# Adaptive-norm layer on one core: two pairs of heads taken tile by tile in turn, values for four heads at once, plain transpositions of normalised probabilities, a signal per sum

## Chip, cores and metric

The kernel runs on one core of one Trainium2 chip. The metric is the device time of one execution in microseconds (us), lower is better. Everything is float32 except two small constant matrices.

## The reference

Two sequences (b = 0, 1) of T = 512 tokens, width 256, 16 heads of 16. After a modulated layer norm comes an attention whose heads are mixed twice, on the logits and on the probabilities, then a projection, a second norm, and a feed-forward part with eight experts and a shared one. What matters here is the attention:

```python
def _cross_head_proj(inputs, qw1, qw2, kw1, kw2, qdd, kdd):
    h_q = jnp.einsum('bnts,btin->btsi', inputs, qw1)          # two mixed maps, i = 0, 1
    out = inputs + jnp.einsum('btsi,btin->bnts', h_q, qw2)
    h_k = jnp.einsum('bnts,bsin->btsi', inputs, kw1)
    out = out + jnp.einsum('btsi,bsin->bnts', h_k, kw2)
    out = out + inputs * jnp.transpose(qdd, (0, 2, 1))[:, :, :, None]
    out = out + inputs * jnp.transpose(kdd, (0, 2, 1))[:, :, None, :]
    return out
logits = jnp.einsum('bnth,bnsh->bnts', q, k)
logits = _cross_head_proj(logits, pre_qw1, ..., pre_kdd)
logits = jnp.where(mask, logits, jnp.finfo(jnp.float32).min)   # causal
probs = jax.nn.softmax(logits, axis=-1)
probs = _cross_head_proj(probs, post_qw1, ..., post_kdd)
o = jnp.einsum('bnts,bnsh->bnth', probs, v)
```

## The kernel before

It is written engine by engine: each engine's instructions stand in the order of the code, and semaphores are counted. The attention of a batch runs over 8 pairs of heads (`q`) and, in each, over 4 tiles of 128 queries (`t`); `u` counts these 32 steps, `U = 32 b + u`. Tile `t` sees the `t + 1` key tiles up to its own, so step `t` works on rows of 128, 256, 384 or 512 columns. Eight steps (two pairs, one `g`) are called a **group** here. In step `u`:

- **ScalarE** writes for each of the two heads a weighted copy of the mixed map `HQ` into a PSUM bank and another one into `ZT` (`products`, L639 and L641); it does this one step ahead, for `u + 1`. There are two banks per head, taken in turn.
- **TensorE** adds query times key (L1221, two heads side by side in two row groups of 32) and the key-side mixed maps (L1229: `HK` times a diagonal matrix `DG` of weights, `4 (t + 1)` products of 128 x 128 in a step). `QCg` and `KCg` are copies of rows of `QC` and `KC` that DMAs fetched.
- **GpSimd** sets the upper triangle of the diagonal block in `ZT` (`masked_terms`, L482), and makes the diagonals `DG` of the next pair (L463).
- **VectorE** (`logits`, L891) adds bank and `ZT` into `XH` with the row minimum, and so frees the bank; ScalarE takes the exponential in place with its row sum (L652); VectorE inverts the sum (L901).
- GpSimd makes from the inverted sum the weights `w1r` (L471, 4 numbers a row) and two diagonal matrices `RD` (L474).
- **VectorE** adds the two query-side sums `Hp` of both heads (`query_sums`, L912, four instructions on `XH` and `Hp`, both in SBUF), a step later.
- Five steps later TensorE transposes and normalises in one go, as a product of `XH` and `RD` (`transposes`, L1241) into bank 4 or 5; here the step's number `s` is a key tile, of which `4 - s` query tiles are transposed. ScalarE copies the bank (L661), VectorE adds the two key-side sums `Hk` (`key_sums`, L924, four instructions, one input in PSUM). Each of the two banks is used again as soon as copy and sums have read it.
- Six steps later TensorE multiplies the copies with the values, two heads side by side in two column groups (`values`, L1254); every eight steps the outputs of four heads are copied, transposed and added up (L667, L1262, L933, L934).

The signals `hp_added` and `hk_added` count one for both sums of a head. The second head's first sum waits for the first head's last one: `after(dve, hp_added, 2 * U + j)`, likewise `hk_added`. VectorE's order in a step is: inverted sums of `u - 1`, `logits(u)`, `key_sums(u - 5)`, `query_sums(u - 1)`. ScalarE's: `products(u + 1)`, copy of the transposed, exponentials.

## Time and profile before

| | |
|---|---|
| time, median of 3 runs | 676.83 us (674.4 to 677.9) |
| the profiled execution | 674.0 us, of which the span from first to last instruction is 672.2 us |
| TensorE, matmuls busy | 590.7 us, 88% |
| VectorE busy | 490.0 us, 73% |
| ScalarE busy | 339.1 us, 50% |
| GpSimd busy | 221.5 us, 33% |

Busy shares are means over the whole span. The attention's two loops of 32 steps lie at about 102 to 283 us and 348 to 529 us; a step takes some 5 us there. A matmul of float32 stands in the trace as two records, a transposition as one; PE is the matmul side of TensorE and PEld its weight loads; DVE is VectorE, ACT is ScalarE, POOL is GpSimd.

### The profile page before, as it was taken

What the parts mean: (1) busy time and instruction counts of PE and PEld (TensorE: products, weight loads), DVE (VectorE), ACT (ScalarE), POOL (GpSimd) and SP (SyncE); (2) the same over time, 40 slices, a digit from 0 to 9 for tenths busy, and PEclk for the clock granted to TensorE, in tenths of its full rate; (3) what the DMA queues carried; (4) which work ended last, traced back from release to release, by engine and by line L of the source; (5) the groups of instructions that cost most, each with busy time, mean ns of one, the idle gap of its engine ahead of it and who ended that gap; (6) DMA issues with size and microseconds to landing.
All of it is one profiled execution on the core that took longest, in us unless ns stands there. A gap on an engine that the chain in (4) does not pass through costs nothing.

```text
span 672.2 us, 11500 instructions
## 1 busy us (share of the span) xinstructions
PE 590.7 (88%) x3660; PEld 443.2 (66%) x3660; DVE 490.0 (73%) x1269; ACT 339.1 (50%) x879; POOL 221.5 (33%) x418
## 2 busy tenths in 40 slices
PE   3999998899999998786988999999997785979990
PEld 1887667787777776465857877777876564646650
DVE  5444973889999999665757899999998547644434
ACT  2445628777678774210638678677772212223320
POOL 1000435544454444001535445444532002341104
PEclk9999998899999999899899999999997997789995
DMA  8200010000000000000023010000000420022214
GB/s 299 80 2 0 1 32 0 17 17 17 17 2 17 17 2 1 1 0 1 17 77 97 11 54 18 17 17 18 1 2 1 164 73 0 16 87 71 70 48 133
DMA packets 20475, 25.45 MB, mean 38 GB/s; under 512 B 3296, under 2 KB 16352, under 8 KB 20416
## 3 DMA queue, kind: packets, MB, share of 16 engines
q1 hardware_dynamic: 18928, 20.66, 10.0%
q0 software_dynamic: 1488, 4.07, 2.0%
q8 instruction: 30, 0.49, 0.3%
q14 instruction: 29, 0.24, 0.1%
HBM read 14.49 MB, written 6.03 MB: 31 GB/s over the span
## 4 chain that ended last, share of the span: by engine, by line
PE 70%; DVE 9%; ACT 8%; issue 5%; POOL 3%; DMA 2%; SPq 1%; POOLq 0%; DVEq 0%; ACTq 0%
PE bank L1229 20%; PE bank L1241 10%; PE bank L1221 6%; PE bank L1388 4%; PE bank L1254 3%; PE bank L1299 3%; PE bank L1304 3%; PE bank L1192 3%; PE bank L1181 2%; PE bank L1113 2%; PE bank L1404 2%; PE bank L1170 2%; PE bank L1122 2%; ACT bank L639 2%; ACT big L652 1%
## 5 line engine op out<-in xcount | busy, mean ns | idle before, releaser
L1229 PEld LDWEIGHTS bank<-DG,HK 128*128 128x128 f32 x1280 | 151.5, 196 | 28.4 <-issue 22.7
L1229 PE MATMUL bank<-DG,HK 128*128 128x128 f32 x1280 | 163.9, 284 | 0.0
L924 DVE SCALAR_TENSOR_TENSOR late<-bank,W,late 128x512 f32<-128x512 f32 (+3 forms) x256 | 129.0, 546 | 14.3 <-ACT PT L661 3.8
L463 POOL TENSOR_TENSOR DG<-ident,W 128x512 f32<-128x512 f32 x64 | 71.9, 1127 | 8.2 <-DVE big L834 8.2
L639 ACT ACTIVATE bank<-HQ,W 128x128 f32<-128x128 f32 (+3 forms) x128 | 61.8, 513 | 19.1 <-PE bank L1208 19.1
L471 POOL TENSOR_TENSOR w1r<-W,rsum 128x4 f32<-128x4 f32 x64 | 13.0, 203 | 169.5 <-DVE rsum L901 169.5
L912 DVE SCALAR_TENSOR_TENSOR early<-big,w1r,early 128x128 f32<-128x128 f32 (+3 forms) x128 | 66.2, 558 | 1.1
L661 ACT ACTIVATE PT<-bank 128x512 f32<-128x512 f32 (+1 forms) x64 | 31.1, 486 | 70.9 <-PE bank L1241 70.7
L1221 PE MATMUL bank<-KCg,QCg 32*128 32x128 f32 (+3 forms) x256 | 52.1, 481 | 11.2 <-ACT Y L641 7.7
L448 POOL COPY late<-big 128x256 f32<-128x256 f32 x8 | 4.7, 590 | 121.9 <-issue 62.5
L1221 PEld LDWEIGHTS bank<-KCg,QCg 32*128 32x128 f32 x256 | 19.8, 183 | 36.8 <-issue 36.1
L652 ACT ACTIVATE big<-big,rowmin 128x128 f32<-128x128 f32 (+3 forms) x64 | 35.3, 553 | 9.0 <-DVE rowmin L891 8.4
L1042 DVE SCALAR_TENSOR_TENSOR Y<-Y,bank 128x256 f32<-128x256 f32 x23 | 9.7, 420 | 38.5 <-ACT Y L713 38.5
L912 DVE SCALAR_TENSOR_TENSOR early<-X,w1r,early 128x128 f32<-128x128 f32 (+3 forms) x64 | 35.0, 588 | 0.0
L912 DVE SCALAR_TENSOR_TENSOR early<-late,w1r,early 128x128 f32<-128x128 f32 (+3 forms) x64 | 32.5, 550 | 1.1
L718 ACT ACTIVATE hT<-bank 128x256 f32<-128x256 f32 x23 | 8.8, 384 | 41.3 <-PE bank L1395 41.3
L661 ACT ACTIVATE big<-bank 128x384 f32<-128x384 f32 (+1 forms) x64 | 22.2, 373 | 14.7 <-PE bank L1241 13.8
L687 ACT ACTIVATE hT<-bank 128x256 f32<-128x256 f32 x8 | 3.1, 384 | 52.2 <-PE bank L1310 52.2
L641 ACT ACTIVATE X<-HQ,W 128x128 f32<-128x128 f32 (+1 forms) x64 | 28.5, 493 | 0.0
L953 DVE TENSOR_TENSOR ou<-bank,W 128x256 f32<-128x256 f32 x16 | 6.0, 420 | 30.8 <-PE bank L1304 30.8
L1388 PE MATMUL bank<-big,O 128*128 x60 | 28.2, 593 | 0.0
L1254 PE MATMUL bank<-PT,VK 128*32 128x512 f32 (+1 forms) x128 | 27.7, 512 | 0.0
(230 smaller groups left out, 1274.4 us busy)
## 6 DMA issues: line engine op xcount, KB each, us to landing
QCg<-QC SPq DMA_DIRECT2D x16, 128.0 KB, 2.2
KCg<-KC SPq DMA_DIRECT2D x16, 128.0 KB, 2.3
big<-in_gate_w SPq DMA_DIRECT2D x8, 256.0 KB, 3.8
big<-in_up_w SPq DMA_DIRECT2D x8, 256.0 KB, 3.9
big<-in_down_w SPq DMA_DIRECT2D x8, 256.0 KB, 4.7
slots_in<-late SPq DMA_DIRECT2D x1, 1920.0 KB, 11.4
DG<-slots_in POOLq DMA_DIRECT2D x15, 128.0 KB, 2.3
slots_out<-PT SPq DMA_DIRECT2D x15, 128.0 KB, 1.7
```

The lines of the kernel that those rows point to most:

```text
L463: pool.tensor_tensor(DG[:, q % 2, s, :, :, :], bc(bc(ident[:, :], 1, 2), 1, R), bc(w2, 3, P), ALU.mult).then_inc(pair_ready, 1)
L639: act.activation(bank[u % 2 * 2 + j][:, 0:P * (t + 1)], HQ[:, 0, TRI[t]:TRI[t + 1]], ACT.Copy, scale=weight(b * TI + t, 0, 2, 2 * q + j))
L641: ins = act.activation(ZT[u % 2][j][:, 0:P * (t + 1)], HQ[:, 1, TRI[t]:TRI[t + 1]], ACT.Copy, scale=weight(b * TI + t, 0, 3, 2 * q + j))
L652: act.activation(x, x, ACT.Exp, bias=rowmin[:, t, j:j + 1], scale=-1.0, accum_out=rowsum[:, t, j:j + 1]).then_inc(exp_done, 1)
L661: act.activation(PTS[u % 2][j][:, 0:P * (TI - s)], bank[4 + j][:, 0:P * (TI - s)], ACT.Copy).then_inc(pt_ready, 1)
L912: ins = dve.scalar_tensor_tensor(hp, XH[q % 2][j][:, TRI[t]:TRI[t + 1]], w1r[:, t, r, j:j + 1], hp, ALU.mult, ALU.add)
L924: ins = dve.scalar_tensor_tensor(hk, bank[4 + j][:, 0:P * (TI - s)], weight(b * TI + s, 3, r, 2 * q + j), hk, ALU.mult, ALU.add)
L1221: pe.matmul(bank[u % 2 * 2 + j][:, 0:P * (t + 1)], QCg[row:row + 32, P * t:P * (t + 1)], KCg[row:row + 32, 0:P * (t + 1)], start=False, st ...
L1229: mm = pe.matmul(bk[:, s * P:(s + 1) * P], HK[:, r, off:off + P], DG[:, p, s, r, j, :], start=False, stop=(s == t and r == R - 1), skip_gr ...
L1241: mm = pe.matmul(bank[4 + j][:, (t - s) * P:(t - s + 1) * P], XH[q % 2][j][:, TRI[t] + s * P:TRI[t] + (s + 1) * P], RD_T[q % 2][t][:, j, : ...
L1254: mm = pe.matmul(bank[6 + g % 2][col:col + 32, P * s:T], VK[:, s, 2 * q + j, :, :].rearrange("p u h -> p (u h)"), PTS[u % 2][j][:, 0:P * ( ...
L1388: mm = pe.matmul(bank[n % 2][:, :], src[:, c, :], w[:, c, :], start=(c == 0), stop=(c == KT - 1))
```

## The change

Step `u` now means pair `2 (u // 8) + u % 2` and tile `u // 2 % 4`: the two pairs of a group take turns at each tile. The transpositions run 8 steps behind. GpSimd multiplies `XH` itself with the inverted sums, in place (`normalised`), so that `w1r` and `RD` are gone, the query sums take the weights themselves, and the transposition is TensorE's transpose with the constant identity. The values of both pairs' tile (four heads, four column groups) are computed together at every odd step. Each sum gives a signal, and a sum waits for the one before the previous. `QC` and `KC` are read directly, without row copies. The first tile's diagonals are doubled (`DG0`). The loads of the first four experts stand together, and the value factors `VW` (L490) come after the loop.

```diff
-        T_LAG, K_LAG, V_LAG, O_LAG = 5, 5, 6, 7
+        T_LAG, O_LAG = 2 * TI, 2 * TI + 1
         def at(u):
-            return u % TI, u // TI
+            return u // 2 % TI, 2 * (u // (2 * TI)) + u % 2
...
-                def sum_weights(u):
+                def normalised(u):
                     pool.wait_ge(rsum_ready, U + 1)
-                    after(pool, hp_added, 2 * (U - TI) + 2)
-                    pool.tensor_tensor(w1r[:, t, :, :], weights_of(b * TI + t)[:, 2, 0:2, 2 * q:2 * q + 2],
-                                       bc(rsum[:, t, :], 1, R), ALU.mult).then_inc(w1r_ready, 1)
-                    after(pool, pt_mm, 2 * (U - 2 * TI) + 2)
-                    pool.tensor_tensor(RD_T[q % 2][t], bc(ident[:, :], 1, 2), bc(rsum[:, t, :], 2, P), ALU.mult).then_inc(rd_ready, 1)
+                    for j in range(2):
+                        x, i = XH[q % 2][j][:, TRI[t]:TRI[t + 1]], q % 2 * 2 + j
+                        pool.tensor_scalar(x, x, rsum[:, t, i:i + 1], None, ALU.mult).then_inc(normal_ready, 1)
...
                 def query_sums(u):
                     for j in range(2):
-                        after(dve, hp_added, 2 * U + j)
+                        dve.wait_ge(normal_ready, 2 * U + j + 1)
                         for r in range(R):
                             hp = Hp[:, r, TRI[t]:TRI[t + 1]]
-                            ins = dve.scalar_tensor_tensor(hp, XH..., w1r[:, t, r, j:j + 1], hp, ALU.mult, ALU.add)
-                        ins.then_inc(hp_added, 1)
+                            after(dve, hp_added, 4 * U + 2 * j + r - 1)
+                            dve.scalar_tensor_tensor(hp, XH..., weight(b * TI + t, 2, r, 2 * q + j), hp, ALU.mult, ALU.add).then_inc(hp_added, 1)
...
                 def transposes(u):
-                    pe.wait_ge(rd_ready, U - s + TI)
                     for j in range(2):
-                        after(pe, hk_added, 2 * (U - 1) + j + 1)
+                        pe.wait_ge(normal_ready, 2 * (U - 2 * s + 2 * TI - 2) + j + 1)
+                        after(pe, hk_added, 2 * (2 * (U - 1) + j + 1))
                         after(pe, pt_ready, 2 * (U - 1) + j + 1)
                         for t in range(s, TI):
-                            mm = pe.matmul(bank[4 + j]..., XH..., RD_T[q % 2][t][:, j, :], start=True, stop=True)
+                            mm = pe.transpose(bank[4 + j]..., XH..., ident[:, :])
...
-                def values(u):
+                def values(v):
+                    pe.wait_ge(pt_ready, 4 * v0 + 4)
+                    for i in range(4):
+                        mm = pe.matmul(bank[6 + g % 2][32 * i:32 * i + 32, P * s:T], VK[:, s, 4 * g + i, :, :]..., PTS[(2 * v0 + i // 2) % 3][i % 2]...,
+                                       start=(s == 0), stop=(s == TI - 1), tile_position=(0, 32 * i), skip_group_check=True)
```

On VectorE, a stretch of two steps in the middle of the loop. L891 (ISA) and after the change L872 are `logits`, L924 and L905 the key sums, L912 and L894 the query sums. Before:

```order
L901 RECIPROCAL rsum<-rowsum 128x2
L891 ISA X,rowmin<-bank,X 128x384
L891 ISA rowmin 128x1
L891 ISA late,rowmin<-bank,X 128x384
L891 ISA rowmin 128x1
L924 SCALAR_TENSOR_TENSOR late<-bank,W,late 128x384 x4
L912 SCALAR_TENSOR_TENSOR early<-X,w1r,early 128x256 x2
L912 SCALAR_TENSOR_TENSOR early<-late,w1r,early 128x256 x2
```

The same place after it, tile 2 of a group's first pair:

```order
L883 RECIPROCAL rsum<-rowsum 128x2
L905 SCALAR_TENSOR_TENSOR late<-bank,W,late 128x256 x4
L872 ISA X,rowmin<-bank,X 128x384
L872 ISA rowmin 128x1
L872 ISA late,rowmin<-bank,hT 128x384
L872 ISA rowmin 128x1
L894 SCALAR_TENSOR_TENSOR early<-big,W,early 128x256 x4
```

The key sums now stand ahead of `logits`, and the same number of sums is left.

On ScalarE, around the products of the first 512-column tile of a pair (`products`: L639 and L641 before, L621 and L623 after; copies of the transposed: L661, L643; exponentials: L652, L634). Before:

```order
L639 ACTIVATE bank<-HQ,W 128x512 x2
L641 ACTIVATE hT<-HQ,W 128x512
L641 ACTIVATE Y<-HQ,W 128x512
L661 ACTIVATE big<-bank 128x384 x2
L652 ACTIVATE big,rowsum<-big,rowmin 128x384 x2
```

After, the step of tile 2 of a group's second pair:

```order
L643 ACTIVATE big<-bank 128x256 x2
L621 ACTIVATE bank<-HQ,W 128x512 x2
L623 ACTIVATE X<-HQ,W 128x512
L623 ACTIVATE hT<-HQ,W 128x512
L634 ACTIVATE big,rowsum<-big,rowmin 128x384 x2
```

The copy of the transposed now comes ahead of the products instead of behind them.

## Rows read from the trace of the kernel before

**Rows 1.** Windows of one pair each: length, busy (x records) by engine, clock, DMA share, GB/s
```profile
184.67:204.99 20.32, 20.04 (x154) 15.57 (x153) 19.21 (x53) 14.96 (x40) 9.53 (x20) 1.00 0.06 15
204.99:225.72 20.73, 20.44 (x158) 15.92 (x157) 20.06 (x55) 15.32 (x41) 9.97 (x20) 1.00 0.06 15
```
**Rows 2.** The chain that ended last: start us, us, what (x records)
```profile
184.67 1.98 PE bank L1229 x16
186.65 1.79 PE bank L1241 x16
...
194.02 0.98 PE bank L1254 x4
195.01 1.06 PE bank L1221 x4
196.06 3.77 PE bank L1229 x32
```
**Rows 3.** Plain transpositions ahead of the second loop, in the chain and by line
```profile
326.15 2.18 PE bank L1170 x20
L1170 PE MATMUL bank<-ident,late 128*128 128x128 f32 x160 | 21.9, 300 | 3.6 <-DVE late L851 2.5 <-ACT mod L550 0.7 <-DVE late L856 0.4
```
**Rows 4.** VectorE's timeline: start us, us, engine, line, operation, tiles and shape, x instructions
```profile
193.59 0.61 DVE L912 SCALAR_TENSOR_TENSOR early<-late,w1r,early 128x128 f32<-128x128 f32 x2
197.44 0.87 DVE L912 SCALAR_TENSOR_TENSOR early<-X,w1r,early 128x256 f32<-128x256 f32 x2
198.35 0.88 DVE L912 SCALAR_TENSOR_TENSOR early<-late,w1r,early 128x256 f32<-128x256 f32 x2
200.79 1.85 DVE L924 SCALAR_TENSOR_TENSOR late<-bank,W,late 128x256 f32<-128x256 f32 x4
```
**Rows 5.** VectorE and ScalarE by shape, 184.67 to 225.53 us: x instructions | busy us, mean ns
```profile
L924 DVE SCALAR_TENSOR_TENSOR late<-bank,W,late 128x256 f32<-128x256 f32 x8 | 3.5, 478 | 0.3
L891 DVE CUSTOM_DVE_ANT_0 X<-bank,hT 128x512 f32<-128x512 f32 x1 | 0.7, 669 | 0.0
L891 DVE CUSTOM_DVE_ANT_0 big<-bank,X 128x128 f32<-128x128 f32 x2 | 0.5, 280 | 0.0
L933 DVE TENSOR_TENSOR O<-bank,DD 128x256 f32<-128x256 f32 x1 | 0.4, 418 | 0.0
L652 ACT ACTIVATE big<-big,rowmin 128x384 f32<-128x384 f32 x2 | 1.2, 608 | 0.1
```
**Rows 6.** GpSimd's timeline at three places: diagonals, mask, a copy of 512 columns
```profile
185.46 1.04 POOL L463 TENSOR_TENSOR DG<-ident,W 128x512 f32<-128x512 f32 x1
186.45 0.29 POOL L482 TENSOR_SCALAR_AFFINE_SELECT hT<-hT 128x128 f32<-128x128 f32 x1
68.27 0.60 POOL L453 COPY late<-big 128x512 f32<-128x512 f32 x1
```
**Rows 7.** VectorE and GpSimd where query sums and diagonals meet
```profile
121.66 2.53 DVE L912 SCALAR_TENSOR_TENSOR early<-X,w1r,early 128x512 f32<-128x512 f32 x2
122.15 1.49 POOL L463 TENSOR_TENSOR DG<-ident,W 128x512 f32<-128x512 f32 x1
```
**Rows 8.** ScalarE's timeline in the step that makes the products of a 512-column tile
```profile
190.94 1.28 ACT L639 ACTIVATE bank<-HQ,W 128x512 f32<-128x512 f32 x2
192.17 0.71 ACT L641 ACTIVATE hT<-HQ,W 128x512 f32<-128x512 f32 x1
193.39 0.47 ACT L661 ACTIVATE big<-bank 128x384 f32<-128x384 f32 x1
```
**Rows 9.** VectorE's first and fifth `logits` and last key sum in the first batch's loop
```profile
104.76 0.29 DVE L891 CUSTOM_DVE_ANT_0 X<-bank,X 128x128 f32<-128x128 f32 x1 [3.96 <-PE bank L1229]
121.25 0.27 DVE L891 CUSTOM_DVE_ANT_0 big<-bank,X 128x128 f32<-128x128 f32 x1
280.62 0.61 DVE L924 SCALAR_TENSOR_TENSOR late<-bank,W,late 128x128 f32<-128x128 f32 x2 [0.18 <-ACT big L661]
```
**Rows 10.** A window of 2 us at the loop's end, columns as in the first group
```profile
274.00:276.00 2.00, 2.00 (x8) 1.43 (x10) 1.14 (x2) 0.92 (x2) 0.00 (x0) 0.52 0.00 0
```

More of the change, by code:

```diff
@@ L187, in adaln_layer @@
         OT = spare(T)
+        DG0 = [DG[:, :, 0, :, :, :], spare(2 * R * 2 * P).rearrange("p (a r j c) -> p a r j c", a=2, r=R, j=2)]
         assert cut[0] <= E * EW
@@ L493, in _ @@
                 pool.wait_ge(k_ready, (b + 1) * 2 * TI)
-                for s in range(TI):
-                    diagonals(0, s)
+                for u in range(2):
+                    diagonals(u)
                 masked_terms(0)
                 for u in range(STEPS + 1):
-                    t, q = at(u)
                     if u >= 1:
-                        sum_weights(u - 1)
-                    if q + 1 < PAIRS:
-                        diagonals(q + 1, t)
+                        normalised(u - 1)
+                    if u + 2 < STEPS:
+                        diagonals(u + 2)
                     if u + 1 < STEPS:
                         masked_terms(u + 1)
-                    if STEPS - TI < u <= STEPS:
-                        for i in range(2):
-                            value_factors(2 * (u - STEPS + TI - 1) + i)
+                for i in range(TI * R):
+                    value_factors(i)
             for t in range(NT):
@@ L670, in _ @@
                 products(1)
-                for u in range(STEPS + V_LAG + 1):
-                    t, q = at(u)
+                for u in range(STEPS + O_LAG):
+                    if u >= O_LAG and (u - O_LAG) % (2 * TI) == 2 * TI - 1:
+                        own_copied((u - O_LAG) // (2 * TI))
+                    if T_LAG <= u < STEPS + T_LAG:
+                        transposed(u - T_LAG)
                     if 1 <= u and u + 1 < STEPS:
                         products(u + 1)
-                    if 0 <= u - T_LAG < STEPS:
-                        transposed(u - T_LAG)
                     if u < STEPS:
                         exponentials(u)
-                    if u - V_LAG >= 0 and (u - V_LAG) % (2 * TI) == 2 * TI - 1:
-                        own_copied((u - V_LAG) // (2 * TI))
                 for i in range(TI + 2):
@@ L920, in key_sums @@
                         dve.wait_ge(pt_ready, 2 * U + j + 1)
-                        after(dve, hk_added, 2 * U + j)
                         for r in range(R):
                             hk = Hk[:, r, TRK[s]:TRK[s + 1]]
-                            ins = dve.scalar_tensor_tensor(hk, bank[4 + j][:, 0:P * (TI - s)], weight(b * TI + s, 3, r, 2 * q + j), hk, ALU.mult, ALU.add)
-                        ins.then_inc(hk_added, 1)
+                            after(dve, hk_added, 4 * U + 2 * j + r - 1)
+                            dve.scalar_tensor_tensor(hk, bank[4 + j][:, 0:P * (TI - s)], weight(b * TI + s, 3, r, 2 * q + j), hk, ALU.mult, ALU.add).then_inc(hk_added, 1)
                 def own_outputs(g):
@@ L1220, in logits @@
                         row = 64 * p + 32 * j
[L1221 removed]
+                        pe.matmul(bank[u % 2 * 2 + j][:, 0:P * (t + 1)], QC[row:row + 32, g, P * t:P * (t + 1)], KC[row:row + 32, g, 0:P * (t + 1)],
                                   start=False, stop=False, tile_position=(row, 0), skip_group_check=True)
[L1223 removed]
+                    pe.wait_ge(pair_ready, U + 1)
                     for j in range(2):
@@ L1228, in logits @@
                                 off = TRK[s] + P * (t - s)
-                                mm = pe.matmul(bk[:, s * P:(s + 1) * P], HK[:, r, off:off + P], DG[:, p, s, r, j, :], start=False, stop=(s == t and r == R - 1), skip_group_check=True)
+                                mm = pe.matmul(bk[:, s * P:(s + 1) * P], HK[:, r, off:off + P], diagonal(q, s)[:, r, j, :], start=False, stop=(s == t and r == R - 1), skip_group_check=True)
                         mm.then_inc(logit_mm, 1)
```

130 lines of the change are left out of this document (53 added, 77 removed).

## Prediction

> **What bounds it now.** I read the windows of two neighbouring pairs first [rows 1]. The reader is to see two engines near their end at once: of 20.32 and 20.73 us TensorE is busy for 20.04 and 20.44, VectorE for 19.21 and 20.06; ScalarE (15) and GpSimd (10) have slack, and the clock is full. The two windows together are a group of eight steps, 41.0 us. Then the chain that ended last [rows 2]: it stays on TensorE nearly throughout. So TensorE is the bound today, and the question is what stands right behind it.
>
> TensorE's bill per pair from the same chain [rows 2], where x counts records and a float32 product is two of them: 40 products of L1229 are 80 records, 16 of which take 1.98 us and 32 take 3.77, so about 9.6 us; 20 of L1241 are 40 records at 1.79/16 = 0.112 us, 4.5 us; the four steps of L1221 about 3.0 us (1.06 at 512 columns); the four of L1254 about 2.7 us (0.98 at 512 columns). With half of the output transposes that is 20.1 us, what [rows 1] shows.
>
> VectorE's bill needs start-to-start times, since its instructions overlap. A row of two less one length [rows 4, 5]: 0.88 - 0.48 = 0.40 us at 256 columns; at 128, two lengths of about 0.345 in 0.61, 0.265; by the same slope 0.53 at 384 and 0.67 at 512. Four sums at each width are 7.46 us per pair, query and key sums together 14.9. To that come the minima (0.28 us at 128 columns to 0.67 at 512 [rows 5], each less about 0.07 of overlap: 0.41, 0.67, 0.94 and 1.28 for two heads, 3.3 in all), four reciprocals (0.3), and the waits between one head's sums and the next's: 198.35 - 197.44 = 0.91 us, less 2 x 0.40, is 0.11 for a query sum; 1.85 - 0.478 - 3 x 0.40 = 0.17 for a key sum [rows 4, 5]. I take 0.29 us a step. A group is 2 x (14.9 + 3.3 + 0.3) + 8 x 0.29 + 0.84 (outputs, two of 0.42 [rows 5]) = 37.0 + 2.3 + 0.84 = 40.2 us of 41.0. VectorE follows TensorE by 0.8 us.
>
> **The change, part by part.**
> - *Plain transposition.* Twenty records of the transpositions at L1170 take 2.18 us, 0.109 each, and there are 160 records for 160 transpositions [rows 3]. So a transposition is one record and L1241 costs half: 4.5 to 2.2 us per pair.
> - *Four heads at once.* Two heads' four records of 512 columns take 0.98 us [rows 2]; 512 columns in four passes one behind another would be 4 x 512/128 x 0.109 = 1.7 us, so the two column groups run beside each other. Four groups are not in the trace: bounds are 0.98 (all beside each other) and 1.96. I take the lower end plus 0.1, since the nearest row shows two at no loss. Saves 1.2 us per pair.
> - TensorE then needs 20.1 - 2.3 - 1.2 = 16.6 us per pair, 33.3 per group: it stops being the bound.
> - *A signal per sum.* A sum waits for the last but one, which ended about when the last began. The 2.3 us per group go. Bounds: all or nothing of it; I take all, as the two sums of one head, with no wait on each other, show 0.40 and not 0.51.
> - *Query sums on normalised rows.* Same instruction, same shapes: nothing on VectorE. Its group is then 37.0 + 0.84 = 37.9 us, if nothing waits.
> - *Normalising on GpSimd.* Removed: `w1r` 0.2 and `RD` 0.6 us a step. Added: two one-input operations over 128 (t + 1) columns. Not in the trace with a per-row factor: below, the mask (0.29 at 128) and the copy (0.60 at 512) [rows 6], above, the two-input diagonals (1.04 at 512). I take the copy's, being one-input too. Both heads: 0.6, 0.8, 1.0, 1.2 us, 3.6 per pair against 3.2 before. GpSimd's group stays at 21 us. Cover: the query sums of `u - 1` stand behind key sums and minima of step `u`, 2.3 to 3.1 us, and normalising plus the diagonals ahead of the masks end after 1.6 to 2.3 us.
> - *Contention.* The query sums have both inputs in SBUF. Where they met the diagonals, two took 2.53 us, where 0.75 + 0.67 = 1.42 are due, and the diagonals 1.49 and not 1.04 [rows 6, 7]: they exclude each other. Key sums and minima, with one input in PSUM, show their usual lengths beside GpSimd. The GPSIMD Engine Reference of the Trainium skill, in its table of SBUF interfaces, names this contention for Vector instructions with two SBUF inputs; the trace agrees. In the middle the diagonals are over before the query sums start; in the first group, without key sums in front, they are not.
> - *Row copies gone, QC read directly:* their DMAs were hidden, as was SP's queue; value factors behind the loop (8 x 0.65 us) lie under the drain; expert loads gathered early meet no reader until the experts. Nothing, and nothing lost with this cover while the drain is over 6 us. In the other direction, no cover is removed.
> - *Order on ScalarE: a new wait.* Products of `u + 1` now stand behind the copies of the transposed. At 512 columns products take 1.28 + 0.6 + 0.6 = 2.45 us [rows 8], TensorE then needs 1.06 + 3.77 = 4.83 us [rows 2], and the second head is ready only at the end. For tile 3 of the first pair: ScalarE begins the step before it 0.8 us ahead of VectorE (the second head's exponential, 0.61 us at 384 columns [rows 5], and the read of its sum end some 0.8 us after the minima, while VectorE has 1.6 us of query sums), so ready at -0.8 + 0.77 (copies) + 2.45 + 4.83 = 7.25 us; VectorE asks at 4.75 (its step) + 1.06 (key sums) + 0.64 = 6.45. It waits 0.8 us. For tile 3 of the second pair TensorE is busy till then and needs 0.22 + 4.83 more: another 0.55. The other steps come out with 0.2 us or more to spare except one 0.1. Sum 1.5 us per group, so 39.4 against 41.0.
> - *Ramp.* First minimum to the fifth (tile 0 of the next pair) is 121.25 - 104.76 = 16.5 us for four steps without transposed work [rows 9]. Now eight steps run so: 31 us (a bit under 2 x 16.5, the table load falls once).
> - *Drain.* Behind the last minimum stand the query sums of two steps and eight steps of key sums: 2.7 + 2.7 + 0.1 + 12.3 = 17.8 us, plus waits of the loop bank, copy, sum, bank. Per head that loop is 4 x 0.109 + 0.6 + 0.3 at 512 (the copy is 0.47 at 384 columns [rows 8]) (level with two sums, 1.33), 0.2 us over them at 128: 1.9 us in all. At half clock 3.5 more; before, the granted clock here was 0.52 in one window [rows 10], behind a pause of TensorE. I take 3.5 us. Together 21.2.
>
> **Sum.** Before, first minimum to end of the last key sum is 281.2 - 104.8 = 176.5 us [rows 9]. After: 31 + 3 x 39.4 + 21.2 = 170.4. That is 6.1 us a batch, 12 for two. TensorE comes out of a thin drain and may run the following stage's first matmuls at 1.2 GHz: I give back 1. So 11 us: 674.0 of the profiled execution becomes 663; it lay 2.8 below the median of the runs, 676.8, which becomes **665.8, say 665**.
>
> **Rivals.**
> 1. *All waits hidden* (chance 0.20). ScalarE and TensorE run ahead more than I allow. Group 37.9, ramp 29, drain 19.5: 29 + 113.7 + 19.5 = 162.2, 28 us off: 648. For it: TensorE has 4.6 us of slack per group; against: two PSUM banks per head let it run only so far.
> 2. *GpSimd blocks the query sums; slower* (0.15). If a per-row factor costs as two inputs, 2.1 us at tile 3 and 1.7 at tile 2: then diagonals end at 3.15 us against sums starting at 2.45 (0.7 lost at the last step), 0.3 and 0.1 at others, 1.1 per group, and 4 in the ramp: 7.3 a batch, 680. From 1.2 us per 512-column operation on it is slower than before; at 2.0 us the eight losses (5.05 - 2.45 = 2.6 at worst) add to 8 per group, 30 a batch and more: 725. Against: the copy's 0.60.
> 3. *The clock falls inside the loop* (0.12). At tiles 0 and 1 TensorE has 5.6 us of work in 10 us of VectorE's. A stretch of about 3.4 us at 1.2 GHz per group costs 1.7 us of TensorE; if it lands ahead of tile 3 it adds to the wait there: 3 x 1.7 x 2 = 10 us, 675, no change. For it: the half clock in [rows 10]. Against: pauses here should be under 2 us.
> 4. *The signals give nothing* (0.06): 2.3 us stay in each group, 14 us in all, 679. VectorE: DVE Perf Modes of the Trainium skill, section on the DRAIN, measures copies with a signal after each as equal to copies without, "the semaphore costs nothing extra here"; by that the edit is worth nothing. The rows speak against it: 0.51 across heads, 0.40 within [rows 4].
>
> That the transpositions or four heads save nothing on TensorE hardly matters: 33.3 us would become 40 at worst, again today's time.
>
> **Numbers.** Forecast family (655 to 673) 0.47. A measurement of this kernel tells 0.5%, 3.4 us, from no change. Faster: 0.47 + 0.20 + 0.02 of rival 3 = 0.69. Same: most of rivals 3 and 4 = 0.14. Slower: 0.17. Range 648 (rival 1) to 681 (rival 2 at the two-input price).
>
> **What would show it.** L1219 (transposes) with 320 records and not 640; L1230 at four records of 512 for about 1 us; in the middle windows TensorE about 33 us busy of 39 and VectorE about 37; VectorE's idle time in front of L872 waiting for L1207 at 512 columns, 0.5 to 0.8 us each; GpSimd's L458 at 0.60 us for 512 columns; query sums at 0.75 us beside it; a drain of 21 us. The forecast is wrong if VectorE is busy for less than 90% of a middle window, if the query sums lengthen in the middle, or if the clock leaves full there.

## The result: slower

The changed kernel takes 694.73 us (median of 4 runs, 692.3 to 698.9); the kernel before, run beside it, 677.37 us (674.4 to 678.7). The ratio is 1.028, 95% interval 1.025 to 1.031. Predicted were 665 us, faster.

| | before | after |
|---|---|---|
| span of the profiled execution | 672.2 us | 692.3 us |
| TensorE, matmuls busy | 590.7, 88% | 573.7, 83% |
| VectorE busy | 490.0, 73% | 507.9, 73% |
| GpSimd busy | 221.5, 33% | 327.5, 47% |
| granted TensorE clock, mean | 0.949 | 0.883 |

TensorE got less to do, as foreseen. VectorE got more, which nothing in the change asks for, and GpSimd 106 us more. The windows of the second and third group, in the columns of [rows 1], with two rows of the list of waits (engine, tile, line, who was waited for, us in total, times, longest):

```profile
142.80:184.00 41.20, 36.18 (x268) 26.78 (x268) 40.82 (x105) 29.80 (x81) 33.84 (x41) 0.96 0.00 1
184.00:226.80 42.80, 38.88 (x268) 29.41 (x268) 41.21 (x108) 30.00 (x81) 34.01 (x41) 0.88 0.01 2
PEld bank L1219 <- POOL late L458: 24.7, 20, 3.3
DVE late L872 <- PE bank L1207: 10.1, 19, 1.3
```

VectorE is busy for 40.8 us of 41.2, and has become the bound. The group that was to take 39.4 us takes as long as before, or longer.

**Why VectorE is longer.** GpSimd's normalising by shape in the changed kernel, then what took its place in two experiments (x instructions | busy us, mean ns | idle us before them, and whom they waited for most). The changed kernel:

```profile
L458 POOL TENSOR_SCALAR big<-big,rsum 128x512 f32<-128x512 f32 x16 | 24.8, 1563 | 4.8 <-DVE rsum L883 4.6
L458 POOL TENSOR_SCALAR big<-big,rsum 128x128 f32<-128x128 f32 x16 | 9.4, 602 | 9.9 <-DVE rsum L883 9.9
```

With an in-place copy, which leaves the normalising out (a_copy), and with a two-input multiply (a_tt):

```profile
L458 POOL COPY big<-big 128x512 f32<-128x512 f32 x16 | 9.4, 615 | 25.8 <-DVE rsum L883 25.8
```

```profile
L458 POOL TENSOR_TENSOR big<-big,rsum 128x512 f32<-128x512 f32 x16 | 16.3, 1042 | 15.2 <-DVE rsum L883 15.2
```

The one-input instruction with a factor costs 1.56 us at 512 columns. That is 2.5 times the copy by which it was priced, and more than the two-input one that was to be the upper end. What that does, on GpSimd and VectorE at the seam of two groups (compare [rows 7]):

```profile
181.56 3.10 POOL L458 TENSOR_SCALAR big<-big,rsum 128x512 f32<-128x512 f32 x2
184.63 1.44 POOL L449 TENSOR_TENSOR DG<-ident,W 128x512 f32<-128x512 f32 x1
...
184.43 3.58 DVE L894 SCALAR_TENSOR_TENSOR early<-big,W,early 128x512 f32<-128x512 f32 x4
```

Normalising ends 3.1 us after it began, so the diagonals behind it start at 184.63, when the query sums are running. Four of these take 3.58 us; four at 0.67 start to start are 2.75. Over a batch the lengths of the 128 query sums add to 85.5 us, before 72.1; the key sums, with one input in PSUM, keep theirs (68.9, before 69.8). Mostly it is the two-input diagonals that collide. Beside L458 alone it matters when a 512-column sum begins: from 0.5 us into L458 on it stays at 0.74 us, while the two sums that began 0.1 us into it took 1.13.

**Where the loop's time went.** I cut each batch's loop at VectorE's ninth, 17th and 25th pair of minima, and behind the fourth group at the point where the next minima would stand. In the changed kernel the key sums stand ahead of the minima, so its fourth group ends with the key sums of one more step. us, both batches where they differ by over 0.3:

| | 1st group | 2nd | 3rd | 4th | behind it | loop |
|---|---|---|---|---|---|---|
| before | 38.9 / 37.6 | 40.9 | 41.0 | 40.9 | 14.8 / 15.2 | 176.5 / 175.4 |
| predicted | 31 | 39.4 | 39.4 | 39.4 | 21.2 | 170.4 |
| after | 36.5 / 34.6 | 41.2 | 42.8 | 42.9 / 41.1 | 21.5 | 185.0 / 181.2 |

For the row after, these are VectorE's first, ninth and last `logits`, the key sums with which the fourth group ends, the query sums behind them, and the last key sums, which end at 291.26 (compare [rows 9]):

```profile
106.30 0.29 DVE L872 CUSTOM_DVE_ANT_0 X<-bank,X 128x128 f32<-128x128 f32 x1 [4.01 <-PE bank L1207]
142.84 0.28 DVE L872 CUSTOM_DVE_ANT_0 X<-bank,X 128x128 f32<-128x128 f32 x1
262.63 0.67 DVE L872 CUSTOM_DVE_ANT_0 big<-bank,Y 128x512 f32<-128x512 f32 x1
267.01 2.71 DVE L905 SCALAR_TENSOR_TENSOR late<-bank,W,late 128x512 f32<-128x512 f32 x4
269.63 3.85 DVE L894 SCALAR_TENSOR_TENSOR early<-big,W,early 128x512 f32<-128x512 f32 x4
290.13 1.13 DVE L905 SCALAR_TENSOR_TENSOR late<-bank,W,late 128x128 f32<-128x128 f32 x4 [0.37 <-ACT big L643]
```

The two loops are 14.3 us longer, of the span's 20.1. The rest, 1.5 ahead of the first loop, 2.3 between them and 2.0 behind, lies in code that the change hardly touches; it varies by 1 to 3 us among all kernels profiled here, and I do not explain it. Behind the fourth group everything runs at the lower TensorE clock. Before the change [rows 10] shows that clock too, but for some 3.5 us: from 266.5 to 281.2 us the mean was 0.88. The changed kernel:

```profile
269.60:291.30 21.70, 13.96 (x62) 5.49 (x60) 17.48 (x35) 5.68 (x14) 6.67 (x9) 0.50 0.00 0
```

0.50 is 1.2 GHz. The clock fell while TensorE waited 2.4 us for GpSimd's L458:

```profile
268.81 1.11 PE L1219 MATMUL bank<-ident,big 128*128 128x128 f32 x4 [2.40 <-POOL big L458]
```

### The profile page after: what moved, and what is told of

It is laid out like the page before. It is cut to its first block, busy times and chain, and to the rows that moved or that the text cites. A ratio compares the mean times of both kernels' runs of the same rounds, so it can differ in the third digit from the quotient of the medians.

```text
span 692.3 us, 10819 instructions
## 1 busy us (share of the span) xinstructions
PE 573.7 (83%) x3340; PEld 414.3 (60%) x3340; DVE 507.9 (73%) x1269; ACT 337.9 (49%) x879; POOL 327.5 (47%) x418
## 4 chain that ended last, share of the span: by engine, by line
PE 54%; POOL 15%; issue 12%; DVE 11%; ACT 4%; DMA 2%; SPq 1%; POOLq 0%; DVEq 0%; ACTq 0%
PE bank L1207 12%; PE bank L1219 5%; PE bank L1364 4%; POOL big L458 4%; PE bank L1199 4%; PE bank L1230 3%; PE bank L1275 3%; PE bank L1280 3%; PE bank L1172 2%; POOL late L458 2%; PE bank L1161 2%; PE bank L1093 2%; PE bank L1380 2%; PE bank L1150 2%; PE bank L1102 2%
## 5 line engine op out<-in xcount | busy, mean ns | idle before, releaser
L1207 PE MATMUL bank<-DG,HK 128*128 128x128 f32 x1024 | 139.1, 289 | 0.0
L1207 PEld LDWEIGHTS bank<-DG,HK 128*128 128x128 f32 x1024 | 128.4, 202 | 14.9 <-issue 12.4
L905 DVE SCALAR_TENSOR_TENSOR late<-bank,W,late 128x512 f32<-128x512 f32 (+3 forms) x256 | 122.8, 538 | 9.2 <-ACT PT L643 5.6
L458 POOL TENSOR_SCALAR big<-big,rsum 128x128 f32<-128x128 f32 (+3 forms) x64 | 68.6, 1083 | 24.9 <-DVE rsum L883 24.7
L894 DVE SCALAR_TENSOR_TENSOR early<-big,W,early 128x128 f32<-128x128 f32 (+3 forms) x128 | 78.0, 669 | 0.0
L621 ACT ACTIVATE bank<-HQ,W 128x128 f32<-128x128 f32 (+3 forms) x128 | 62.3, 522 | 19.1 <-PE bank L1188 19.1
L1199 PE MATMUL bank<-KC,QC 32*128 32x128 f32 (+3 forms) x256 | 54.7, 505 | 6.7 <-ACT hT L623 6.7
L634 ACT ACTIVATE big<-big,rowmin 128x128 f32<-128x128 f32 (+3 forms) x64 | 35.5, 554 | 44.5 <-DVE rowmin L872 44.0
L1219 PE MATMUL bank<-ident,big 128*128 128x128 f32 x160 | 33.1, 329 | 26.5 <-POOL big L458 19.1
L458 POOL TENSOR_SCALAR X<-X,rsum 128x128 f32<-128x128 f32 (+3 forms) x32 | 34.6, 1083 | 40.1 <-DVE rsum L883 39.4
L1207 PEld LDWEIGHTS bank<-big,HK 128*128 128x128 f32 x256 | 37.6, 216 | 14.7 <-issue 11.8
L1207 PE MATMUL bank<-big,HK 128*128 128x128 f32 x256 | 46.4, 316 | 0.0
L643 ACT ACTIVATE PT<-bank 128x512 f32<-128x512 f32 (+3 forms) x86 | 33.3, 425 | 23.2 <-PE bank L1219 23.1
L1219 PEld LDWEIGHTS bank<-ident,big 128*128 128x128 f32 x160 | 21.4, 166 | 35.7 <-POOL big L458 23.4
L894 DVE SCALAR_TENSOR_TENSOR early<-X,W,early 128x128 f32<-128x128 f32 (+3 forms) x64 | 41.0, 680 | 0.6 <-POOL X L458 0.5
L894 DVE SCALAR_TENSOR_TENSOR early<-late,W,early 128x128 f32<-128x128 f32 (+3 forms) x64 | 40.1, 665 | 0.0
L634 ACT ACTIVATE X<-X,rowmin 128x128 f32<-128x128 f32 (+3 forms) x32 | 18.0, 562 | 37.5 <-DVE rowmin L872 37.4
L458 POOL TENSOR_SCALAR late<-late,rsum 128x128 f32<-128x128 f32 (+3 forms) x32 | 34.7, 1083 | 0.0
## 6 DMA issues: line engine op xcount, KB each, us to landing
slots_in<-late SPq DMA_DIRECT2D x1, 1920.0 KB, 11.8
```

Source lines behind the costliest of these rows:

```text
L458: pool.tensor_scalar(x, x, rsum[:, t, i:i + 1], None, ALU.mult).then_inc(normal_ready, 1)
L621: act.activation(bank[u % 2 * 2 + j][:, 0:P * (t + 1)], HQ[:, 0, TRI[t]:TRI[t + 1]], ACT.Copy, scale=weight(b * TI + t, 0, 2, 2 * q + j))
L634: act.activation(x, x, ACT.Exp, bias=rowmin[:, t, i:i + 1], scale=-1.0, accum_out=rowsum[:, t, i:i + 1]).then_inc(exp_done, 1)
L643: act.activation(PTS[U % 3][j][:, 0:P * (TI - s)], bank[4 + j][:, 0:P * (TI - s)], ACT.Copy).then_inc(pt_ready, 1)
L894: dve.scalar_tensor_tensor(hp, XH[q % 2][j][:, TRI[t]:TRI[t + 1]], weight(b * TI + t, 2, r, 2 * q + j), hp, ALU.mult, ALU.add).then_inc(hp ...
L905: dve.scalar_tensor_tensor(hk, bank[4 + j][:, 0:P * (TI - s)], weight(b * TI + s, 3, r, 2 * q + j), hk, ALU.mult, ALU.add).then_inc(hk_add ...
```

## Experiments

Two theories at the start. **G**: GpSimd's price. **O**: the order of the steps, by pairs in turn with its lag of eight, costs more than the old one, by its long end at a low clock or in its queues. Kernels named a_ start from the changed kernel, those named b_ from the one before; in the b_ kernels that normalise on GpSimd, L473 is the normalising and L464 the diagonals. The kernel before, run beside each set, had medians of 675.5 to 676.9 us.

| | median us (range) | ratio to before, 95% |
|---|---|---|
| a_copy | 684.3 (683.1 to 685.7) | 1.012 (1.010 to 1.014) |
| a_tt | 689.4 (684.8 to 690.6) | 1.018 (1.013 to 1.022) |
| a_dg | 691.5 (689.8 to 692.9) | 1.023 (1.020 to 1.025) |
| a_rd | 698.8 (695.7 to 699.4) | 1.031 (1.028 to 1.034) |
| b_sig | 676.1 (674.2 to 677.5) | 0.999 (0.997 to 1.001) |
| b_norm | 699.6 (698.3 to 701.3) | 1.034 (1.031 to 1.037) |
| b_sn | 683.0 (682.0 to 685.4) | 1.008 (1.005 to 1.011) |
| a_warm4 | 692.3 (689.9 to 696.5) | 1.023 (1.018 to 1.028) |
| a_vl | 700.3 (698.3 to 701.9) | 1.036 (1.033 to 1.040) |
| a_act | 735.6 (734.8 to 736.3) | 1.088 (1.086 to 1.091) |
| a_vlat | 735.1 (731.8 to 736.6) | 1.087 (1.083 to 1.091) |
| b_snt | 671.2 (670.8 to 672.8) | 0.993 (0.990 to 0.995) |
| a_warmall | 693.8 (692.1 to 699.4) | 1.030 (1.024 to 1.035) |
| b_snti | 712.6 (710.6 to 713.2) | 1.054 (1.050 to 1.057) |
| b_sntd | **662.3** (660.9 to 663.2) | 0.980 (0.977 to 0.984) |
| a_imm | 694.5 (one run) | |
| b_lag7 | 685.2 (683.5 to 686.0) | 1.013 (1.009 to 1.016) |
| b_vf | 664.6 (663.0 to 665.7) | 0.982 (0.978 to 0.985) |

### GpSimd's part, in the changed kernel

```diff
 a_copy, a_tt, a_imm: the normalising (a_copy and a_imm leave it out, their results are not normalised)
-pool.tensor_scalar(x, x, rsum[:, t, i:i + 1], None, ALU.mult)
+pool.tensor_copy(x, x)                                                              # a_copy
+pool.tensor_tensor(x, x, rsum[:, t, i:i + 1].broadcast_to([P, P * (t + 1)]), ALU.mult)  # a_tt
+pool.tensor_scalar(x, x, 1.0, None, ALU.mult)                                       # a_imm
 a_dg: GpSimd's order
-normalised(u - 1); diagonals(u + 2); masked_terms(u + 1)
+diagonals(u + 2); normalised(u - 1); masked_terms(u + 1)
 a_rd: normalising undone, as before the change
-pool.tensor_scalar(x, x, rsum[:, t, i:i + 1], None, ALU.mult)
+pool.tensor_tensor(w1r[:, t, :, js], weights..., bc(rsum[:, t, js], 1, R), ALU.mult)
+pool.tensor_tensor(RD_T[q % 2][t], bc(ident[:, :], 1, 2), bc(rsum[:, t, js], 2, P), ALU.mult)
-mm = pe.transpose(bank[4 + j]..., XH..., ident[:, :])
+mm = pe.matmul(bank[4 + j]..., XH..., RD_T[q % 2][t][:, j, :], start=True, stop=True)
```

> The changed kernel with the multiplication by the inverted sums left out: GpSimd copies each row block onto itself instead, so the probabilities stay unnormalised. Theory G (the per-row multiplication on GpSimd, 1.56 us at 512 columns, is what went wrong: it pushes the diagonals into the query sums and holds up the transpositions): the copy should take 0.60 us at 512 columns, the query sums' total length should fall from 86 to about 74 us a batch, and the time should be 664 to 674 us. Rival O (the order by pairs in turn, the lag of eight steps and the long drain are the cause): 688 us or more, with the query sums short again. Rival T (the clock, because TensorE has less to do): at or above 690, with the granted clock at or below 0.89.

> The changed kernel with the per-row factor given as a second tensor input that repeats along the row (two-input multiplication) instead of a per-row scalar. Estimate from the diagonals' 1.04 us for 512 columns: 0.5 us less per operation at 512 columns, 0.2 less at 128. But with two inputs in SBUF it may itself exclude the query sums, where the per-row form did not (0.74 us beside it). Theory G: 680 to 690 us. Rival O: 692 to 697.

> The changed kernel with GpSimd's order in a step changed: the diagonals first, then the normalising, then the masks. The normalising keeps its 1.56 us. Theory G with the collision as its main part: the two-input diagonals no longer meet the query sums, the sums' total length falls from 86 to about 75 us a batch, time 676 to 686 us. If instead the lateness of the normalised rows is the main part (transpositions waiting for GpSimd), it stays at 690 to 697. Rival O: 692 to 697.

> The changed kernel with the normalising undone: GpSimd makes the small weights and the diagonal matrices of the inverted sums as before, TensorE transposes by a product with them (two records each, 640 in all); order by pairs in turn, values for four heads and a signal per sum stay. Theory G: 664 to 676 us, TensorE busy for about 38 us of a 39 to 40 us group. Rival O: 688 us or more. Rival T: lower than the changed kernel by the clock alone, with the clock back at 0.94.

> The changed kernel with the normalising as a multiplication by the constant 1.0 in place of the per-row inverted sum, same instruction otherwise; it leaves the normalisation out. If the factor per row is what makes the instruction 2.6 times the copy: 0.3 us at 128 and 0.6 at 512 columns, and a time near 684 us as with the copy. If the instruction itself is slow on GpSimd: 0.60 to 1.56 us as in the changed kernel, and 692 to 697 us.

The copy wins 10.4 us of the 17.4: its groups are 39.1 and 41.0 us and the query sums' lengths fall to 72.3. The two-input form wins 5.3. Diagonals first (a_dg) wins 3.2, but the query sums' lengths stay at 83.5: the diagonals then meet the sums of the step before. a_imm shows that the factor's kind matters little:

```profile
L458 POOL TENSOR_SCALAR big<-big 128x512 f32<-128x512 f32 x16 | 23.6, 1491 | 5.1 <-DVE rsum L883 5.1
```

Theory G holds for about 10 us in this order, and no more. a_rd has cheap GpSimd work and query sums of 72.0 us, the TensorE and GpSimd work of before but for the values, and is still slower than before by 22 us. In its second group TensorE is busy for 41.8 us of 42.7, and VectorE waits 3.1 us for its logits. So O must hold too.

### The same parts in the old order

```diff
 b_sig (L912, and likewise L924): a signal for each sum
-after(dve, hp_added, 2 * U + j)                 # once per head
+after(dve, hp_added, 4 * U + 2 * j + r - 1)     # ahead of each sum
 b_norm: normalised() in place of w1r and RD, pe.transpose in place of the product with RD
 b_sn: both.   b_snt: b_sn with the two-input multiply of a_tt
```

> The kernel before with one edit of the change alone: each sum gives its own signal and waits for the last but one. In the changed kernel a sum that so waits starts 0.39 to 0.40 us after the one before it at 256 columns, where 0.51 stood before. If the wait on the previous sum is what costs 0.11 to 0.18 us, the same shows here, VectorE's work per group of eight steps goes from 40.2 to about 38 us, and TensorE, at 40 us, holds the group at 40 to 41: 670 to 676 us, a gain of 1 to 6 us, mostly from the drain and the ramp. If a signal costs nothing in itself, start-to-start stays at 0.51 and the time within 675 to 678.

> The kernel before with the normalising on GpSimd and the plain transpositions of the change, in the old order, pair by pair, with the old lags, signals and values. Theory G (GpSimd's 0.60 to 1.56 us per normalising is what made the change slower): here too the query sums wait for it or collide with the diagonals, about 10 us over the two batches, and the time is 682 to 692 us. Theory O (the order by pairs in turn, with its lag of eight steps, is what made it slower): TensorE's 2.2 us per pair show as a gain up to VectorE's 40.2 us per group, and the time is 668 to 677 us.

> The kernel before with normalising on GpSimd, plain transpositions and a signal per sum: what of the change is left when the order of the steps stays pair by pair. Theory O: VectorE's 38 us per group and TensorE's 35.5 now both lie under the 41.0 of before, 655 to 670 us. Theory G: no better than 677, since GpSimd's 8.7 us of normalising and 4.2 us of diagonals per pair collide with the query sums as they do in the changed kernel.

> The kernel before, in its order pair by pair, with a signal per sum, plain transpositions, and the normalising as a two-input multiply. The query sums, 84 us per batch with the normalising by a per-row factor, should fall to 73 to 75, VectorE's group from 42.3 to 39.5 or 40, and the ramp and drain stay: 666 to 674 us, faster than both kernels. Rival: no gain on the 683.0 of the per-row form, since the two-input multiply itself keeps VectorE off its SBUF operands: 680 to 686 us.

b_sig changes nothing although VectorE is busy for less (483.2 us, before 490.0), since TensorE still holds the group at 40.9 us. b_norm makes VectorE the bound, with a group of 45.1 us. b_sn adds to that the signals of b_sig, and now they are worth 16.5 us: the group falls to 42.3. b_snt wins 11.8 us more by the form of one GpSimd instruction. In b_sn the query sums' lengths are 84 us, so theory G was seen here as well. Here L473 alone lengthens a sum too: the second head's L473 and the first head's sums both follow the first head's L473, so they begin together, and the first sum takes 1.17 us and not 0.74 (1.83 for two, where 1.42 are due):

```profile
210.91 1.56 POOL L473 TENSOR_SCALAR late<-late,rsum 128x512 f32<-128x512 f32 x1
210.97 1.83 DVE L911 SCALAR_TENSOR_TENSOR early<-X,W,early 128x512 f32<-128x512 f32 x2 [0.25 <-POOL X L473]
```

But b_sn holds all of the change except the order and what comes with it, and is 11.7 us faster than the changed kernel. Its groups are no shorter (42.3, 42.1, 41.6); behind the fourth it needs 15.2 us, and the changed kernel 21.5. The same comparison in the two-input form gives a larger figure: b_snt is 18.2 us faster than a_tt.

### The order: clock, queues, lag

```diff
 a_warm4: in 7 steps behind the loop, and a_warmall: also 10 in the first two steps of groups 2 to 4
+for i in range(4):
+    pe.matmul(<free bank>[:, 0:P], ident[:, :], ident[:, :], start=True, stop=True)
 a_vl: values(v) behind the transposition of the next step, outputs one step later
 a_act: ScalarE's order
-transposed(u - T_LAG); products(u + 1); exponentials(u)
+products(u + 1); transposed(u - T_LAG); exponentials(u)
 a_vlat: a_vl, a_act and a_tt together
 b_snti: b_snt with the change's order in a step: key_sums before logits on VectorE,
         transposed before products on ScalarE, transposes before logits on TensorE
```

> The changed kernel with four more 128 x 128 products of the identity (float32, eight records, about 0.9 us at full clock) into a free bank in each of seven steps of the drain, results not used. Theory T (TensorE's half clock in the drain, 30 us of 1.2 GHz in either batch, is a cause of the drain's 28.6 us): the granted clock stays full there, the drain falls to 25 us or under, and the stage behind it begins faster; 686 to 690 us in place of 694.7. Rival (the drain is VectorE's sums and the loop of two banks): 693 to 700 us, though the clock is full.

> The changed kernel with products of the identity into free banks, results not used: ten per step in the first two steps of groups 2, 3 and 4 of the loop (about 2.3 us each at full clock) and four in each of seven steps of the drain. Theory T (the clock inside the loop and in the drain costs 5 us or more over the two batches): 684 to 690 us, with the granted clock above 0.95 in the loop. Rival (VectorE is full where the clock falls, so that only the drain gains): 690 to 696 us.

> The changed kernel with the values one step later: TensorE takes them behind the transposition of the next step, not directly behind that of their own. In the changed kernel's drain the chain goes from a transposition over its copy (0.60 us) to the values (1.94 us at half clock) and only then to the next transposition. Theory V (the values, right behind their own transposition, hold up TensorE's queue): the drain of 28.6 us falls by about the copy and values of four pairs of steps, less what VectorE's sums cover, to 24 to 26 us, and the loop's groups by 0 to 1 us; 684 to 691 us. Rival (VectorE's sums and the clock set the drain): 692 to 697 us.

> The changed kernel with ScalarE's products of the next step ahead of the copies of the transposed, as before the change. The prediction charged 1.5 us per group to the order it undoes. If that term is right: 3 to 8 us less over the two batches, 687 to 692 us. Rival: the copies, now behind 2.45 us of products, free the banks and feed the key sums later and take the gain back; 693 to 700 us.

> The changed kernel with three edits: values one step later, ScalarE's products ahead of the copies, and the normalising as a two-input multiply (1.04 us at 512 columns in place of 1.56, and the query sums' lengths at 74 and not 86 us per batch). If the three costs lie one behind another the gains add up to 12 to 18 us: 677 to 683 us. If they hide one another: 684 to 689 us, no better than the two-input multiply alone, 689.4.

> The kernel before, pair by pair, with signals, plain transpositions and two-input normalising (671.2 us), and now with the change's order inside a step: key sums ahead of the minima on VectorE, copies ahead of the products on ScalarE, transpositions ahead of the logits on TensorE. If the order inside a step is what costs the changed kernel its 12 us: 676 us or more. If it is the pairing and the lag: 668 to 674 us.

*Clock.* a_warmall raises the mean granted clock from 0.883 to 0.930, and the stretch behind the fourth group falls from 21.5 to 18.4 and 20.2 us. The median is 0.9 us lower, less than its runs differ. a_warm4: 2.5 us. In the second group VectorE is full while TensorE is slow. In the third it is not quite, it waits up to 0.76 us for the logits:

```profile
196.55 0.42 DVE L872 CUSTOM_DVE_ANT_0 late<-bank,hT 128x256 f32<-128x256 f32 x1 [0.76 <-PE bank L1207]
```

But with the clock there at 0.96 in place of 0.88, a_warmall's third group is still 42.8 us, and its second 41.0. So the clock in the middle is worth next to nothing.

*Values.* My theory V fell: a_vl is 5.5 us slower than the changed kernel. The stretch at the end was shorter in one batch only (21.0 and 18.5), and the second group went from 41.2 to 44.1.

*ScalarE.* Undoing the order that the prediction charged with 1.5 us per group costs 41 us. ScalarE's timeline of a_act:

```profile
200.66 0.39 ACT L634 ACTIVATE big<-big,rowmin 128x128 f32<-128x128 f32 x1
200.95 0.19 ACT L634 ACTIVATION_READ_ACCUMULATOR big<-big,rowmin 128x1 f32 x1
201.05 0.86 ACT L621 ACTIVATE bank<-HQ,W 128x256 f32<-128x256 f32 x2
201.84 0.49 ACT L623 ACTIVATE Y<-HQ,W 128x256 f32<-128x256 f32 x1
202.24 0.49 ACT L623 ACTIVATE big<-HQ,W 128x256 f32<-128x256 f32 x1
202.64 0.84 ACT L643 ACTIVATE big<-bank 128x384 f32<-128x384 f32 x2
205.77 0.51 ACT L634 ACTIVATE X<-X,rowmin 128x256 f32<-128x256 f32 x1 [2.29 <-DVE rowmin L872]
```

and VectorE's of the same place:

```profile
203.14 2.19 DVE L905 SCALAR_TENSOR_TENSOR late<-bank,W,late 128x384 f32<-128x384 f32 x4 [1.64 <-ACT big L643]
205.25 0.41 DVE L872 CUSTOM_DVE_ANT_0 X<-bank,X 128x256 f32<-128x256 f32 x1
```

As the change puts key sums ahead of the minima, the copies that they wait for stand in a ring: minima, exponentials, products, copies, key sums, next minima. With the products in it the ring is longer than VectorE's work. VectorE waits 1.64 us for the copy, then ScalarE 2.29 us for VectorE. So the change's order on ScalarE goes with its order on VectorE and can't be undone alone. a_vlat, in which I hoped to add three gains, is no faster than a_act: VectorE waits 58 us for ScalarE's copies. b_snti shows the other side: brought into the old order with its lag of five, the change's order in a step costs 41.4 us. It swaps on three engines at once, so what each swap costs is not shown. The waits point to TensorE, whose transpositions now stand ahead of the logits and wait for rows that are just being normalised (its weight loads 50 us in all, in b_snt 9), and VectorE waits for the logits:

```profile
PEld bank L1238 <- POOL big L473: 25.8, 21, 3.1
DVE big L890 <- PE bank L1226: 17.4, 19, 1.8
```

*Lag and diagonals.* The last three, from b_snt:

```diff
 b_sntd: b_snt, with GpSimd's diagonals of tile 0 moved from the step of tile 0 to that of tile 1
-if q + 1 < PAIRS:
-    diagonals(q + 1, t)
+if q + 1 < PAIRS and t > 0:
+    for s in ((0, 1) if t == 1 else (t,)):
+        diagonals(q + 1, s)
 b_lag7: b_sntd with another lag
-T_LAG, K_LAG, V_LAG, O_LAG = 5, 5, 6, 7
+T_LAG, K_LAG, V_LAG, O_LAG = 7, 7, 8, 9
 b_vf: b_sntd with the eight value factors behind the loop
```

> As the 671.2 us kernel, with one edit on GpSimd: the diagonals of tile 0 are made one step later, together with those of tile 1, so that none follow the 512-column normalising. In the 671.2 us kernel only the query sums of 512 columns meet the diagonals there, 1.53 us in place of 0.74. If that is all: query sums' lengths 80.3 to 73 or 74 us per batch, VectorE's group 40.7 to 38 or 39.5, and 658 to 667 us. Rival: TensorE or ScalarE holds the group at 40.7, 669 to 673 us.

> The 662.3 us kernel (pair by pair, signals, two-input normalising, diagonals of tile 0 one step later) with transpositions and key sums seven steps behind in place of five, values and outputs with them. Theory L (key sums that leave the first steps come back behind the last, where their banks, copies and sums wait for one another): the stretch behind the fourth group grows from 15.2 us by the 3.7 us of two key steps (384 and 512 columns of them at most 4.8) and 1 to 3 us of waits, the first group falls by less than that, and the time is 664 to 670 us. Rival (moved work costs nothing): 660 to 664 us.

> The 662.3 us kernel with GpSimd's eight value factors behind the loop, as in the change, and not two by two in its last four steps. The prediction counted nothing for it. If it is nothing: 660 to 665 us. If they collide with the last query sums of 512 columns (3.85 us for four in the changed kernel, where 2.75 are due), and nothing is won in the last group: 664 to 667 us.

b_sntd is **faster than both kernels, 662.3 us**. In b_snt only the 512-column query sums met diagonals (1.30 to 1.53 us), because normalising 512 columns (2.04 us) pushed them there. Without them, the seam of two pairs on GpSimd and VectorE:

```profile
181.59 2.04 POOL L473 TENSOR_TENSOR big<-big,rsum 128x512 f32<-128x512 f32 x2 [1.62 <-DVE rsum L901]
183.58 0.75 POOL L481 TENSOR_SCALAR_AFFINE_SELECT hT<-hT 128x128 f32<-128x128 f32 x1
...
182.87 3.35 DVE L912 SCALAR_TENSOR_TENSOR early<-big,W,early 128x512 f32<-128x512 f32 x4
```

The lengths are 76.7 us, the group 39.1, with VectorE busy in 38.2 of 38.5 us of two windows. b_vf costs 2.2 us, 1.3 when each is set against the kernel before beside it, too little to be told; its groups are the same and its first ones vary, so I leave it at "no gain".

b_lag7 is the sharpest run: two steps of lag alone cost 22.8 us. The stretch behind the fourth group goes from 15.1 and 15.3 to 20.3 and 19.5 us, the first group does not shorten (37.6 and 35.0, from 35.4 and 35.5), and groups go from 39.1 to 40.6 and 41.4, where a 512-column tile and the 512-column key sums now fall into one step. Of the end, VectorE's wait for a copy while banks, copies and sums go round in turn:

```profile
277.33 1.97 PE L1239 MATMUL bank<-ident,big 128*128 128x128 f32 x8
278.54 0.60 ACT L661 ACTIVATE PT<-bank 128x512 f32<-128x512 f32 x1 [1.82 <-PE bank L1239]
279.17 0.75 DVE L923 SCALAR_TENSOR_TENSOR late<-bank,W,late 128x512 f32<-128x512 f32 x1 [1.81 <-ACT PT L661]
```

## Why the prediction was wrong

- *TensorE's savings: right.* L1219 (transpositions) has 320 records, plain transpositions are one each. Four heads' values, eight records, take 0.86 us at 384 and 0.64 at 256 columns where the clock is full, two heads' before took 0.84 and 0.62, so four column groups do run beside each other. TensorE was busy for 36.2 us of the second group, before 40.4, and not 33.3: part of it ran at the lower clock.
- *Signals: right in mechanism.* Four key sums of 256 columns fit in 1.66 us, in [rows 4] in 1.85. A signal itself costs nothing, and what cost 0.11 to 0.18 us was waiting for the instruction just ahead. VectorE: DVE Perf Modes of the Trainium skill, section on the DRAIN, says the first half, and the trace agrees: b_sig is no slower. Rival 4 had read from it that the edit is worth nothing. In b_sig that was the outcome, for another reason (TensorE bound it), and from b_norm to b_sn the edit brought 16.5 us.
- *GpSimd's normalising: the first step that failed.* I took the copy's 0.60 us at 512 columns, called the two-input diagonals' 1.04 the upper end, and it was 1.56. Both rows were of other instructions. Rival 2 had the place, the mechanism and the point (1.2 us) from which it decides. The measured price lies between the two it was worked out for (680 us at 1.04, 725 at 2.0); I gave it 0.15, against it only "the copy's 0.60", one row for a price on which everything hung. GPSIMD Engine Reference of the Trainium skill, section Engine selection, calls one-input work "roughly line-rate". The trace disagrees: 0.96 us for 384 more columns is 2.5 ns a column, while the copy takes 0.8 and VectorE's minima about 1. Measured price of this step: 10.4 us (a_copy). Of the prediction's three signs of being wrong two showed: the query sums lengthened in the middle, and the clock left full there (0.96 and 0.88). The third did not, VectorE was busy for 99% and 96%.
- *Group of 39.4 us: right but for GpSimd in the second group, too short for the later ones.* With the copy the second group is 39.1 and 39.4 us, the later ones 39.9 to 42.4. There VectorE waits 1.09 and 0.52 us for L1207 at 512 columns, where 0.8 and 0.55 were foreseen. In the changed kernel, with VectorE fuller, it waits 0.2 us in the second group and 0.6 to 2.3 in the later ones, the longest at 256 columns, which the prediction had no wait for. And the order on ScalarE is not a cost that could be had back alone (a_act).
- *Ramp: the second step that failed.* 31 us were taken as twice a stretch of four steps that ended before any key sums. In the changed order the key sums of step 0 stand ahead of the ninth minima, 2.7 us more. The first group took 36.5 and 34.6; the other 2.8 and 0.9 us were not taken apart.
- *Drain: right only in sum.* 21.2 was forecast and 21.5 measured, yet its 17.8 us count the query sums of a step that the group already holds, 2.7 too many; that error and the ramp's cancel in the sum. It says eight steps of key sums, and its 12.3 us are seven, which is what these cuts hold. And 17.8 with 1.9 and 3.5 is 23.2; 21.2 comes out, to 0.1, only if the 3.5 hold the waits too. Read so and without the 2.7, I had 18.5 us and it took 21.5: 0.8 for the outputs, left out, 1.1 for value factors beside the last query sums (3.85 us where 2.75 are due; the prediction let them "lie under the drain" and counted nothing), and the rest waits.
- *The order was the third step: never priced by itself, and the largest term.* In these cuts the lag of eight moves the key sums of two steps, 2.1 and 1.6 us of VectorE's work, from the first group to behind the fourth, which is zero in sum. Measured from b_sn to the changed kernel: 2.1 and 1.5 us won in the first group, 6.3 lost behind the fourth, twice. With the two-input form (b_snt to a_tt) it is 0.4 and 3.9 won, 6.3 and 6.9 lost. The prediction saw 7.9 us of gain and 6.4 of loss in these two.
- *Clock (rival 3): the place was right, the price was not.* Inside the loop it fell to 1.2 GHz in stretches, as told, and next to nothing of it could be won back there (a_warmall). With the drain it is 1 to 2.5 us in all.

Put together: GpSimd's form and collisions cost some 10 us in the new order. The new order, with its lag and what comes with it, has three prices: 11.7 us with the one-input form (b_sn to the changed kernel), 18.2 with the two-input form (b_snt to a_tt), and 22 with the old normalising (the kernel before to a_rd, which also has a signal per sum). TensorE's and the signals' savings are a gain only where VectorE was not overfilled. The parts do not simply add: GpSimd's two-input form is worth 5.3 us in the new order and 11.8 in the old. a_copy, with GpSimd at the price of the forecast, is still 19 us above it: its loops take 178.5 and 176.8 us where 170.4 were due, 6.9 us of that in the two first groups, 6.5 in the six later ones, 1.2 behind them, and the rest lies outside the loops. What is shown is that the order costs 12 to 22 us: in each batch it loses 6.0 to 7.5 us behind the fourth group and wins 0.4 to 3.9 in the first. How the rest divides between the end's waits, ScalarE's and TensorE's queues, and direct reads and values by four, stays open.

## To carry to other kernels

Price an instruction by a row of the same instruction; where there is none, a bound "from above" taken from another one is no bound, and a rival that hangs on it deserves far more weight. Before charging a cost to one engine's new order, follow the ring of waits through all engines and ask which other order would make it longer. A longer lag moves work to where nothing covers it: count both ends, with the same cuts.

## What was not expected of the hardware

- On GpSimd a float32 multiply in place by a factor takes 0.60, 0.92, 1.24 and 1.56 us at 128, 256, 384 and 512 columns, the same product as a two-input multiply with the factor broadcast 0.40, 0.61, 0.83 and 1.04, and a copy 0.29, 0.40, 0.51 and 0.61. With a constant as the factor it is 1.49.
- The slow one lengthens a two-input sum of VectorE that begins with it (0.06 us behind its start 1.17 us at 512 columns, b_sn), not one that begins 0.5 us or more into it (0.74). The two-input diagonals lengthen a sum and are lengthened: diagonals 1.04 to 1.44 us, a sum 0.74 to 1.53. The masks are slowed themselves (0.29 to 0.74 us) and cost a sum 0.03. The two-input multiply collides as the diagonals do: in b_snt sums that ran beside it and what followed it took 1.30 to 1.51 us.
